# Last stage of a two-layer tower: rounds of two batches on TensorE and ScalarE, maxima in three bfloat16 parts, first scores ahead of the values

### Which function is being tuned?

```python
k_sparse = jnp.take_along_axis(k, idx, axis=2)
v_sparse = jnp.take_along_axis(v, idx, axis=2)
scores = jnp.einsum('bhtd,bhkd->bhtk', q, k_sparse) * scale
attn = jax.nn.softmax(scores, axis=-1)
out = jnp.einsum('bhtk,bhkd->bhtd', attn, v_sparse)
h = h + jnp.einsum('btd,ed->bte', out, Wo)
...
# feed-forward on x = layernorm(h)
r = jax.nn.sigmoid(jnp.einsum('btc,dc->btd', xr, W_r))
k_act = jnp.square(jax.nn.relu(jnp.einsum('btc,dc->btd', xk, W_k)))
out = r * jnp.einsum('btc,dc->btd', k_act, W_v)
h = h + out
```

### What does the change do?

TensorE, ScalarE and the queue of loads and stores loop over two batches instead of four; VectorE and GpSimd keep four. The maxima are split on VectorE in three bfloat16 parts, placed side by side, so that the transpose, the copy and the subtracting matmul work on bfloat16; the constant `minus`, which picks a head's maximum, adds the three parts up. The first scores of the next batch move ahead of the values of this one, and on VectorE the maximum moves ahead of the normalisation, the split behind it.

```diff
@@ -1607,12 +1607,14 @@
         sel = tmp("sel", [P, 2, KT, NP, TOPK, 2], BF16)
         parity = tmp("parity", [P, 2, 2])
         pick = tmp("pick", [P, 32])
-        minus = tmp("minus", [P, KT, 2, TOPK, 2])
+        pick3 = tmp("pick3", [P, 2])
+        minus = tmp("minus", [P, KT, 2, TOPK, 2], BF16)
         head_sum = tmp("head_sum", [P, 2, HD])
         kbd = tmp("kbd", [P, 2, DH, TOPK, 2])
         vv = tmp("vv", [P, 2, NP, 2, HD])
-        mx = tmp("mx", [P, 4, 32])
-        mxT = tmp("mxT", [P, P])
+        mx = tmp("mx", [P, 2, 4, 8])
+        mxp = tmp("mxp", [P, 4, 4, 8], BF16)
+        mxT = tmp("mxT", [P, P], BF16)
         e = tmp("e", [P, 4, 2 * T])
         rec = tmp("rec", [P, DH * T])
         aT = tmp("aT", [P, DH, T])
@@ -1632,6 +1634,7 @@
         psK = own.enter_context(nc.psum_tensor("bps_keys", [P, 512], F32))
         psO = own.enter_context(nc.psum_tensor("bps_values", [P, 512], F32))
         psD = own.enter_context(nc.psum_tensor("bps_sums", [P, 512], F32))
+        psX = psD[:].bitcast(BF16)
         psF = own.enter_context(nc.psum_tensor("bps_ffn", [P, 2, T], F32))
         S = {n: sem("b_" + n) for n in (
             "kv_in0", "kv_in1", "q_in0", "q_in1", "h2_in0", "h2_in1", "sel_ready", "k_summed", "kbd_ready", "v_summed",
@@ -1676,7 +1679,7 @@
 
                 load(At(0))
                 load(At(1))
-                over_four(sp, body)
+                over_batches(sp, body, 4, 2)
                 for n in range(NB - 3, NB):
                     store(At(n))
                 for i in range(2):
@@ -1735,7 +1738,7 @@
                 def largest_turned(at):
                     wait(pe, S["mx_ready"], at.count(1, 1))
                     wait(pe, S["aT_ready"], at.count(1))
-                    turn(psD[:, 0:P], mx[:].rearrange("p s x -> p (s x)"), G.ident[:]).then_inc(S["mx_turned"], 1)
+                    turn(psX[:, 0:P], mxp[:].rearrange("p s c x -> p (s c x)"), G.identb[:]).then_inc(S["mx_turned"], 1)
 
                 def scores_less_largest(at):
                     u = at.slot
@@ -1813,13 +1816,14 @@
                         gather_keys(near[1])
                     if -2 in near:
                         receptance(near[-2])
+                    if 1 in near:
+                        scores(near[1])
                     if 0 in near:
                         values(at)
                     if -2 in near:
                         keys(near[-2])
                     if 1 in near:
                         gather_values(near[1])
-                        scores(near[1])
                     if -2 in near:
                         mixed(near[-2])
                     if 0 in near:
@@ -1834,7 +1838,7 @@
                 gather_values(At(0))
                 scores(At(0))
                 largest_turned(At(0))
-                over_four(pe, body)
+                over_batches(pe, body, 4, 2)
                 body(At(NB))
                 body(At(NB + 1))
 
@@ -1861,7 +1865,7 @@
                 def largest_copied(at):
                     wait(act, S["mx_turned"], at.count(1, 1))
                     wait(act, S["less_summed"], at.count(1))
-                    a.copy(mxT[:], psD[:, 0:P]).then_inc(S["mxT_ready"], 1)
+                    a.copy(mxT[:], psX[:, 0:P]).then_inc(S["mxT_ready"], 1)
 
                 def exps(at):
                     wait(act, S["less_summed"], at.count(1, 1))
@@ -1920,7 +1924,7 @@
                 kept_keys(At(0))
                 kept_values(At(0))
                 largest_copied(At(0))
-                over_four(act, body)
+                over_batches(act, body, 4, 2)
                 body(At(NB))
                 body(At(NB + 1))
 
@@ -1968,9 +1972,16 @@
 
                 def largest(at):
                     wait(dve, S["s_summed"], at.count(1, 1))
+                    steps.after(v.tensor_reduce(mx[:, 0].rearrange("p s (x h) -> p s x h", h=2),
+                                                psS[:].rearrange("p s (x j h) -> p s x h j", j=TOPK, h=2), AX.X, ALU.max))
+
+                def largest_parts(at):
+
                     wait(dve, S["mx_turned"], at.count(1))
-                    v.tensor_reduce(mx[:, :, 0:8].rearrange("p s (x h) -> p s x h", h=2),
-                                    psS[:].rearrange("p s (x j h) -> p s x h j", j=TOPK, h=2), AX.X, ALU.max).then_inc(S["mx_ready"], 1)
+                    steps.after(v.tensor_copy(mxp[:, :, 0], mx[:, 0]))
+                    steps.after(v.tensor_tensor(mx[:, 1], mx[:, 0], mxp[:, :, 0], ALU.subtract))
+                    steps.after(v.tensor_copy(mxp[:, :, 1], mx[:, 1]))
+                    v.tensor_tensor(mxp[:, :, 2], mx[:, 1], mxp[:, :, 1], ALU.subtract).then_inc(S["mx_ready"], 1)
 
                 def normalised(at):
                     wait(dve, S["valued"], at.count(1, 1))
@@ -2026,10 +2037,12 @@
                         mixes(near[-2], 1)
                     if -1 in near:
                         norm3(near[-1])
+                    if 1 in near:
+                        largest(near[1])
                     if 0 in near:
                         normalised(at)
                     if 1 in near:
-                        largest(near[1])
+                        largest_parts(near[1])
                     if -2 in near:
                         finished(near[-2])
 
@@ -2040,14 +2053,17 @@
                 for kt in range(KT):
                     for hg in range(2):
                         r0 = 4 * kt + 2 * hg
-                        steps.after(v.tensor_scalar(minus[:, kt, hg], pick[:, r0:r0 + 2].unsqueeze(1).broadcast_to([P, TOPK, 2]),
+                        steps.after(v.tensor_tensor(pick3[:], pick[:, r0:r0 + 2], pick[:, 8 + r0:8 + r0 + 2], ALU.add))
+                        steps.after(v.tensor_tensor(pick3[:], pick3[:], pick[:, 16 + r0:16 + r0 + 2], ALU.add))
+                        steps.after(v.tensor_scalar(minus[:, kt, hg], pick3[:].unsqueeze(1).broadcast_to([P, TOPK, 2]),
                                                     -1.0, None, ALU.mult))
                 steps.after(v.tensor_copy(head_sum[:], parity[:, 1, :].unsqueeze(2).broadcast_to([P, 2, HD])))
-                steps.after(v.memset(mx[:], 0.0))
+                steps.after(v.memset(mxp[:], 0.0))
                 v.memset(xp[:, :, 0:1], 0.0).then_inc(S["init"], 1)
                 select(At(0))
                 select(At(1))
                 largest(At(0))
+                largest_parts(At(0))
                 over_four(dve, body, [steps])
                 body(At(NB))
                 body(At(NB + 1))
```

### What did one profiled run look like?

How to read it: one execution, slowest core, us unless ns; L and a number is a source line. 1 busy time by engine, 2 the same in 40 slices (tenths; PEclk the granted TensorE clock), 3 DMA queues, 4 the chain that set the end, 5 groups by cost and what they waited for, 6 DMA issues and landing times. The chain is left out here.

```text
span 3693.5 us, 105390 instructions
## 1 busy us (share of the span) xinstructions
PE 3166.3 (86%) x38291; PEld 2517.2 (68%) x38291; DVE 2930.9 (79%) x6133; ACT 2130.8 (58%) x3298; POOL 422.2 (11%) x281
## 2 busy tenths in 40 slices
PE   1799999997999888788789999996399999999998
PEld 1456565655887677576667777775277777777776
DVE  8577777777666999888879999997887777777775
ACT  1688888887555777678734444443144444444443
POOL 1000000000000677300000000000011111111111
PEclk6899999999999999999999999998699999999999
DMA  1111111111676888788856666664133323333231
GB/s 62 58 45 51 45 51 45 51 45 57 239 255 244 298 321 320 277 322 321 305 197 223 213 223 210 224 212 157 55 99 105 105 89 104 105 104 96 96 105 55
DMA packets 191592, 571.60 MB, mean 155 GB/s; under 512 B 21793, under 2 KB 60066, under 8 KB 191394
## 3 DMA queue, kind: packets, MB, share of 16 engines
q1 hardware_dynamic: 191394, 568.55, 44.1%
HBM read 278.01 MB, written 290.46 MB: 154 GB/s over the span
## 5 line engine op out<-in xcount | busy, mean ns | idle before, releaser
L741 ACT ACTIVATE a_e<-a0ps_scores 128x768 f32<-128x768 f32 x512 | 386.6, 807 | 64.1 <-PE a0ps_scores L628 60.0
L1978 DVE RECIPROCAL b_rec<-bps_sums 128x512 f32<-128x512 f32 x64 | 214.9, 3358 | 126.7 <-issue 119.2
L896 PE MATMUL pps_ps<-p_xhl,w_upT_hi 128*128 128x256 f16 x1536 | 257.1, 274 | 64.0 <-DVE p_xhl L911 63.8
L896 PE MATMUL sps_ps<-s_xhl,w_upT_hi 128*128 128x256 f16 x1536 | 257.2, 274 | 59.6 <-DVE s_xhl L911 59.6
L1347 PE MATMUL dps_down<-w_downT_hi,d_ohl 128*128 128x256 f16 x1536 | 263.6, 274 | 14.8 <-DVE d_ohl L1473 14.8
L896 PE MATMUL gps<-g_xhl,w_gateT_hi 128*128 128x256 f16 x1536 | 256.3, 275 | 13.6 <-DVE g_xhl L911 13.6
L1136 POOL TENSOR_TENSOR s_gs<-s_gi,s_sq 128x1536 int32<-128x1536 int32 x64 | 221.2, 3456 | 104.1 <-DVE s_sq L1115 104.1
L643 PE MATMUL a0ps_values<-a_e,a_xv 128*32 128x256 f32 (+1 forms) x4096 | 220.6, 333 | 0.2 <-ACT a_e L741 0.2
L896 PEld LDWEIGHTS pps_ps<-p_xhl,w_upT_hi 128*128 128x128 f16 x1536 | 145.6, 98 | 98.0 <-ACT p_ui L1209 49.1
L896 PE MATMUL gps<-g_xhl,w_gateT_lo 128*128 128x256 f16 x768 | 210.8, 274 | 0.0
L1347 PE MATMUL dps_down<-w_downT_lo,d_ohl 128*128 128x256 f16 x768 | 210.3, 274 | 0.0
(11 more groups left out here) (273 smaller groups left out, 8480.7 us busy)
## 6 DMA issues: line engine op xcount, KB each, us to landing
gate_dram<-g_gate SPq DMA_DIRECT2D x64, 768.0 KB, 3.6
s_gate<-gate_dram SPq DMA_DIRECT2D x64, 768.0 KB, 4.9
gated_dram<-s_gs SPq DMA_DIRECT2D x64, 768.0 KB, 3.6
p_gs<-gated_dram SPq DMA_DIRECT2D x64, 768.0 KB, 5.3
prod_dram<-p_prod SPq DMA_DIRECT2D x64, 768.0 KB, 3.7
d_prod<-prod_dram SPq DMA_DIRECT2D x64, 768.0 KB, 5.8
kv_dram<-d_kv SPq DMA_DIRECT2D x64, 768.0 KB, 3.7
b_kv<-kv_dram SPq DMA_DIRECT2D x64, 768.0 KB, 5.5
```

Of the source, the lines that this page charges most:

```text
L741: a.activation(e[:, n % 4], psS[:, 2 * pr:2 * pr + 2, 0:384], ACT.Exp, scale=ATT_SCALE).then_inc(S["exp_ready"], 1)
L896: ins = mm(out[:, t], w[:, dh, t * P:(t + 1) * P], x[:, dh, :], start=n == 0, stop=n == 3 * DH - 1)
L1978: steps.after(v.reciprocal(rec[:], psD[:]))
```

### How long did it take before?

| what | value |
|---|---|
| time, median of 3 runs | 3700.27 us (3694.86 to 3703.86) |
| the profiled execution: its own time, its span | 3695.46 us, 3693.5 us |
| granted clock of TensorE, mean | 0.961 |
| busy: TensorE, weight loads, VectorE, ScalarE, GpSimd | 86%, 68%, 79%, 58%, 11% |
| 3000 to 3600 us, last stage: TensorE busy in each half | 284.73 and 288.18 us of 300 |
| the same 600 us: TensorE idle before the scores L1746, "issue" | 26.1 us, 9 times, longest 3.2 us |
| the same 600 us: ScalarE waits for the transposed maxima | 156.8 us, 37 times, longest 4.2 us |

### What did the forecast say?

TensorE was taken to set the last stage's pace. From 3700 us: minus 63 for the turns, plus 8 for longer batches, plus 3 for short-loop turns, gives 3648 us; range 3622 to 3676 us, 8 times in 10.

### Faster or slower?

Run time went down by 0.59%.

The changed kernel takes 3674.78 us (median of 5 runs, 3672.93 to 3679.48) where the kernel before takes 3695.24 us beside it: a ratio of 0.9941, 95% interval 0.9926 to 0.9955, so 20 us faster. The forecast was 3648 us, 52 us under the earlier median of 3700; 20 us came. The time lies just inside the range of 3622 to 3676 us.

What follows compares the result with a forecast made beforehand.

Steps and rivals of the forecast that it cites:

- The turns: Last stage, TensorE's four-batch loop: each turn costs 4.85 us because the body is loaded anew; a two-batch body should stay.
- The 63 us: Cost of 13 turns of TensorE's four-batch loop at 4.85 us each, expected to come off with a two-batch body.
- The 3 us allowed for the turns of the short loop: Small costs of 28 turns of the two-batch loop, which may add 3 us.
- the batch at 15.05 to 15.1 us: Ordinary last-stage batch between two transposes of maxima after the change, 0.12 us more than the 14.95 us before.
- the term of +8 us: The longer ordinary batch, 0.12 us more, over 64 batches: 8 us added to the time.
- the waits for VectorE's mix and for ScalarE's keys: Inside a batch, the first projection waits for VectorE's mix, and the moved first scores need keys ScalarE has ready at 3306.79.
- the half microsecond that turns into waiting: Halving the subtraction saves an estimated 0.5 us of TensorE work a batch, all of it then spent waiting.
- its own 0.25 us: The moved first scores begin about 0.25 us later than the values did, and all behind them moves along.
- The four short splits on VectorE: The splits of the maxima, with the reciprocal, should just fit under the projections.
- The other side: Rival, chance 0.08: two-batch body loaded anew too, 15 more turns at 4.85 us, 73 us more, ending at about 3781 us.

### Why the prediction missed

**The main cause of the outcome.** The changed kernel is 20 us faster because TensorE's loop of two batches no longer has its instructions loaded anew in each pass, with a wait for them at the turn. At each of the thirteen turns before, TensorE's idle stretch begins within 0.6 us of the start of an instruction packet and ends 1.5 to 1.7 us after its end. With TensorE's loop alone changed, the kernel before falls from 3696.5 to 3641.5 us; with TensorE's loop alone put back in the changed kernel, it rises from 3674.8 to 3760.2 us. The other parts of the change, bfloat16 maxima and new order, give 36 us back: with all three loops changed (TensorE, ScalarE, loads and stores) and nothing else the kernel took 3639.2 us.

**The turns: right in mechanism and direction, a little too large.** The prediction said that the four-batch body is loaded anew each time (93 packets in 600 us) and that a two-batch body would stay, for 63 us. In the same 600 us of the changed kernel there are none, and the turns vanished. The 63 us took one turn, 4.85 us, the costliest, for all thirteen; the timeline before has turns of 3.5 to 4.85 us over the ordinary batch, 56.9 us together, and the kernel before with only the three loops changed gained 57. That costs the forecast 6 us. The 3 us allowed for the turns of the short loop did not appear: they cost at most 0.03 us each. The Trainium skill ("Runtime: NRT & Kernel Launch", section "Instruction fetch mechanics") has instructions come in blocks of 16 KiB and a taken branch to a target outside a window of two blocks wait for a DMA of the target. The trace agrees on the blocks, with 1.52 MB in 93 packets, 16.3 KB each, and on a wait at the turn, 3.17 us for no semaphore. On the window of two blocks the measurement differs: a body of two batches, an estimated five packets by half of the ten a pass of four, turned back without any packet.

**The step that failed: the batch at 15.05 to 15.1 us, "0.12 more than now ... +8 us".** It is 15.43 us, and so the term of +8 us was in truth some 28. The forecast had the waits for VectorE's mix and for ScalarE's keys right, undersized the second, and missed a third wait. From start to start on TensorE in us, before against after:

| stretch of the batch | before | after | difference |
|---|---|---|---|
| transposes and subtraction, to the gathering of keys | 2.60 | 1.95 | -0.65 |
| gathering of keys, with the wait for VectorE's mix | 0.79 | 1.32 | +0.53 |
| first projection, with the wait for ScalarE's keys | 1.92 | 2.30 | +0.38 |
| gathering of values, with the wait for the squares | 1.28 | 1.52 | +0.24 |

The sum is +0.50 us; the batch grew by 0.48. The first two lines of the table are what the prediction called the half microsecond that turns into waiting; 0.12 us of the gain was left. The third was put at 0.25 us and came to 0.38: in the trace before, the keys are ready 0.17 us after the values start; after the change they are ready 0.08 us later against the projection's start, and the scores start 0.13 us behind them. The fourth, the wait for the squares, was missed altogether: before, 1.1 us of first scores stood between the gathering of values and the second feed-forward matmul, and covered ScalarE's two steps of 0.60 and 0.63 us. Moving the scores forward took that cover away. The prediction also did not add its own 0.25 us in full: it took 0.12 us, which follows from none of its terms. Over 60 batches the 0.36 us that it lacked are some 22 us. The four short splits on VectorE did fit under the projections, as the prediction said: in the steady batch TensorE waits for none of them.

**What was not looked at: the start of the stage.** The prediction put nothing for it. The first batches have no feed-forward of an earlier batch to fill TensorE, and there both halves of the new order show as waits. In the changed kernel the attention's output projection waits 3.37 us for the normalised values, which now stand behind the maximum on VectorE; in the kernel before with only the loops changed it waits 1.80 us. And the moved first scores wait 1.31 and 1.78 us for ScalarE's keys in the first two batches, where with the loops alone they wait for nothing. The timeline of the kernel after, then of the kernel with only the loops changed:

```profile
2666.78 2.92 PE L1777 MATMUL bps_values<-woT,b_aT 128*128 128x256 f32 x8 [3.37 <-DVE b_aT L1990]
```

```profile
2664.40 1.99 PE L1774 MATMUL bps_values<-woT,b_aT 128*128 128x256 f32 x8 [1.80 <-DVE b_aT L1979]
```

The first four intervals between transposes come to 63.8 us against 56.7, which is 7 us, 2 of them the longer batch and 5 the start itself. With the bfloat16 parts and the order of before they come to 57.6 us, so it is the order that costs the start. The 6 us of the turns, the 22 of the batch and these 5, less the 3 that did not appear, are 30 of the 32 us by which the gain of 20 falls short of the 52 forecast.

**Order or splits?** Both cost, and they do not add. Over the kernel with only the loops changed (3639.2), the new order with float32 maxima costs 40 us (3678.7), the bfloat16 parts in the old order 24 us (3663.4), and both together 36 us (3674.8). With the order alone, bfloat16 could only trade TensorE's 0.65 us for a wait of 0.5 us on the mix. In the old order VectorE's 0.85 us of splits delay the release of the feed-forward's accumulator, and everything behind it. So the new order hides the splits but opens two other waits, for the keys and for the squares. No run moved only the first scores or only the maximum, so how the 40 us divide between these two moves is not shown; the waits in the rows point to the scores in the steady batch and to both at the start. The accounts close: 57 us gained by the loops, less about 28 us for 59 batches at 0.48 us, less 7 us at the start, leaves 22 us, against 20 measured.

**The other side.** The prediction gave a chance of 0.08 to a two-batch body that is loaded anew as well. It was not: no instruction packet in 600 us of the steady part. Its price was slightly off as well: if 14 passes have 13 turns, 28 passes have 27, which is 14 turns more and not 15, 68 us and not 73.

### What carries over to other kernels?

When an engine pauses once a loop pass with nothing waited for, and the instruction queue moves packets in step with it, make the loop body shorter before touching its work; here one line, TensorE's loop, was worth 55 us, and more unrolling was what cost. When TensorE is busy throughout, each step in it covers someone else's latency: before moving or shortening one, list for each following step what releases it and how long before TensorE's arrival that is, since here 0.65 us of saved work came back as 1.15 us of three waits. Time a pipeline's first batches apart, for there the chain is bare.

### What did the runs show of the hardware?

A four-batch body was loaded anew in each pass even after 32 matmuls and 32 weight loads a batch had been taken out of it: 87 packets in 600 us against 93, some 10 a pass in both. That the body is just too long for what the engine holds, and that it is then loaded whole, is an inference from these counts; no run tried a body between two and four batches.

What a turn costs depends on more than the number of packets. With the same loop of four the kernel before stopped once at ten of its thirteen turns, for 2.57 to 3.17 us, and at three a second time, for 0.29 to 1.14 us. The shortened body stopped twice at every turn, for 2.49 and 2.63 us at one and 2.32 and 3.22 us at another. The packets do not come in one burst at the turn; they are spread over the whole pass, 3 to 13 us apart. But every long stop goes with one of them. In the kernel before TensorE stops from 3282.22 to 3285.39 us; a packet starts at 3282.39, takes 1.44 us, and the first matmul comes 1.57 us after its end. So it is at all thirteen turns: a packet starts within 0.6 us of the stop's beginning, and TensorE goes on 1.54 to 1.68 us after that packet has ended. At the 26 stops of the shortened body it goes on 1.16 to 1.68 us after a packet that started within 0.5 us of the stop's beginning. This is what shows that TensorE waits there for its instructions. Why there are two stops is less clear. A likely reading is that the loop's start lies elsewhere in its block of instructions, so that the next block is needed before it has come; this was not tested.

The pause is paid twice. Windows of the kernel before around one turn (length of the window; busy time and records of TensorE, weight loads, VectorE, ScalarE, GpSimd; granted clock; DMA share; GB/s):

```profile
3281.00:3285.40 4.40, 1.23 (x11) 0.88 (x9) 3.30 (x7) 2.56 (x6) 0.00 (x0) 1.00 0.37 100
3285.40:3289.70 4.30, 4.30 (x96) 3.87 (x96) 2.16 (x8) 0.76 (x1) 2.23 (x2) 0.60 0.64 210
3289.70:3301.30 11.60, 11.60 (x153) 9.25 (x145) 6.93 (x4) 4.09 (x9) 0.00 (x0) 1.00 0.11 25
```

After 3.17 us without a matmul the granted clock was 0.60 for the next 4.3 us, mostly the lower of the two levels of 1.2 and 2.4 GHz, and the subtraction's 0.62 us became 1.10 us. The waits of 0.16 to 0.56 us that the change brings in did no such thing: over 2700 to 3600 us of the kernel after, with 54 us of idle time in small pieces, the granted clock is 1.00.
